# A decoder layer in one launch: context projections ahead of self-attention, layer norm inside their loop

### Which function is being tuned?

```python
def reference(x, ctx, mask, ...):
    # self-attention, 16 heads of 64, on layernorm(x)
    h = layernorm(x)
    q, k, v = h @ Wq.T, h @ Wk.T, h @ Wv.T            # inner width 1024
    q, k = l2norm(q) * q_scale, l2norm(k) * k_scale
    o = softmax(q @ k.T * 64 ** -0.5) @ v
    x = x + o @ Wo.T + bo
    # cross-attention, 16 heads of 32, keys and values from the context alone
    q, k, v = layernorm(x) @ w_q.T, ctx @ w_k.T, ctx @ w_v.T
    x = x + softmax(where(mask == 0, -1e9, q @ k.T / 32 ** 0.5)) @ v @ w_o.T
    # feed-forward with 64 units of 16 hidden values each
    return x + ffn(layernorm(x))
```

### Which lines change?

The stage of layer norm and the stage of context projections become one, `context_and_norm`, and it runs first. Each of its eight passes also handles two of the sixteen 128-token tiles of x: statistics, normalising, transposing, splitting. The eight PSUM banks are shared out anew: four for k, two for v (four before), two for the transposes. The squares of k get four buffers in place of two. Several buffers are laid over others. The first weights and the first context chunk are loaded and split in halves. Self-attention follows; in its last pair it loads Wo raw. The output projection splits Wo at its entry, in four parts, and splits w_q and w_o as well before its loop.

```diff
-        first_weights = top.enter_context(nc.sbuf_tensor("first_weights", [P, DC, D], F32))
-        first_context = top.enter_context(nc.sbuf_tensor("first_context", [P, DC, HALF], F32))
-        s_first_w, s_first_c = sem("first_w"), sem("first_c")
-
-        def load_first(sp):
-            sp.dma_start(first_weights[:], xwkvT[0].rearrange("(c q) e -> q c e", q=P)).then_inc(s_first_w, 16)
-            sp.dma_start(first_context[:], ctxT[0, 0].rearrange("(c q) t -> q c t", q=P)).then_inc(s_first_c, 16)
+        wo_raw = top.enter_context(nc.sbuf_tensor("wo_raw", [P, EC, D], F32))
 
...
         self_attention(nc, self_sem, x, wqkv, qk_scale, mask, mask_min, attnT_dram, rsum1_dram, ident, ones, ones_block, s_const,
-                       scratch, flags, flag[0], load_first)
+                       scratch, flags, flag[0], (ctxT, xwkvT, k2_dram, v2_dram, norm2_k), wo_xwqT, wo_raw)
...
-            wo_xwq = parts(weights, "wo_xwq", EC + DC)
-            context_projections(nc, sem, ctxT, xwkvT, k2_dram, v2_dram, ones_block, norm2_k, wo_xwqT, wo_xwq,
-                                (first_weights, s_first_w), (first_context, s_first_c))
-            output_projection(nc, sem, "b", attnT_dram, [w[:, 0:EC, :] for w in wo_xwq], bo, x, x1_dram,
-                              ident, query=([w[:, EC:, :] for w in wo_xwq], q2_dram, ones_block, norm2_q, xwoT, xwo))
+            wq = parts(weights, "xwq", DC)
+            output_projection(nc, sem, "b", attnT_dram, wo_raw, bo, x, x1_dram, ident,
+                              query=(wq, q2_dram, ones_block, norm2_q, ((wo_xwqT[EC * P:], wq), (xwoT, xwo))))
 
...
-        with ExitStack() as ctx:
-            tiles = T // P
-            NB = 4
-            xt = ctx.enter_context(nc.sbuf_tensor("ln_x", [P, tiles, D], F32))
...
+        context_and_norm(nc, sem, x, qk_scale, context, wo_raw, xnT_hi, xnT_lo, ident, ones, ones_block, s_const, flags,
+                         (load_weights, split_weights_high, split_weights_low))
...
-                load_first(sp)
+                sp.dma_start(wo_raw[:], wo_xwqT[0:EC * P].rearrange("(c q) e -> q c e", q=P)).then_inc(s_wo, 16)
...
+def context_and_norm(nc, sem, x, qk_scale, context, room, xnT_hi, xnT_lo, ident, ones, ones_block, s_const, flags, unit_weights):
...
+        w_raw = [sb(f"c_wraw{i}", [P, DC, D]) for i in range(2)]
+        c_raw = [room[:, i * DC:(i + 1) * DC, :] for i in range(2)]
+        xt = [w_raw[0][:, i * TILES:(i + 1) * TILES, :] for i in range(2)]
...
+        k_sq = sb("c_ksq", [P, GROUPS, HALF], F32R)
+        v_sb = w_raw[1]
...
+        k_ps = [ctx.enter_context(nc.psum_tensor(f"c_kps{i}", [P, HALF], F32)) for i in range(GROUPS)]
+        v_ps = [ctx.enter_context(nc.psum_tensor(f"c_vps{i}", [P, HALF], F32)) for i in range(2)]
+        x_ps = [ctx.enter_context(nc.psum_tensor(f"c_xps{i}", [P, HALF], F32)) for i in range(TILES)]
...
+            sp.dma_start(both_scales[:], qk_scale.rearrange("p q s -> q p s")).then_inc(s_scales, 16)
+            for k in range(2):
+                sp.dma_start(half(w_raw[0], k), rows(xwkvT[0], k)).then_inc(s_w[k], 16)
+                sp.dma_start(half(c_raw[0], k), rows(ctxT[0, 0], k)).then_inc(s_chalf[k], 16)
+            sp.dma_start(w_raw[1][:], xwkvT[1].rearrange("(c q) e -> q c e", q=P)).then_inc(s_w[2], 16)
             sp.dma_start(c_raw[1][:], ctxT[1, 0].rearrange("(c q) t -> q c t", q=P)).then_inc(s_raw[1], 16)
+            sp.wait_ge(s_whi, 2)
+            sp.wait_ge(s_wlo, 2)
+            for i in range(2):
+                load_tokens(i, i)
+            load_unit_weights(sp, 0)
             with sp.Fori(0, CH) as jc:
...
+            for k in range(2):
+                act.wait_ge(s_w[k], 16)
+                act.activation(half(w_hi[:, 0], k), half(w_raw[0], k), ACT.Copy).then_inc(s_whi, 1)
+                act.wait_ge(s_chalf[k], 16)
+                act.activation(half(c_hi[0], k), half(c_raw[0], k), ACT.Copy).then_inc(s_chi, 1)
+            act.nop().then_inc(s_hi, 1)
+            act.wait_ge(s_const, CONSTS)
+            act.activation(ones_block[:], blocks[:], ACT.Copy)
+            act.wait_ge(s_w[2], 16)
+            act.activation(w_hi[:, 1], w_raw[1][:], ACT.Copy).then_inc(s_whi, 1)
+            split_unit_high(act, 0)
             with act.Fori(0, CH) as jc:
...
                         act.wait_ge(s_mm, 8 * n + g + 17)
-                        act.activation(k_hi[:, g, :], ps[g][:], ACT.Copy).then_inc(s_khi, 1)
-                    for g in range(GROUPS):
-                        act.wait_ge(s_norm, GROUPS * n + g - 1 + GROUPS)
+                        act.activation(k_hi[:, g, :], k_ps[g][:], ACT.Copy).then_inc(s_khi, 1)
+                        act.wait_ge(s_norm, GROUPS * n + g + 1)
                         act.wait_ge(s_khi, GROUPS * n + g + 1)
-                        act.activation(k_sq[:, g % 2, :], words(k_hi[:, g, :]), ACT.Square).then_inc(s_ksq, 1)
+                        act.activation(k_sq[:, g, :], words(k_hi[:, g, :]), ACT.Square).then_inc(s_ksq, 1)
...
                     for t in range(4):
+                        if t == 2:
+                            for i in range(TILES):
+                                act.wait_ge(s_tr, TILES * n + TILES + i + 1)
+                                act.activation(xnT_hi[:, :, bass.ds(TILES * P * n + i * P, P)],
+                                               x_ps[i][:].rearrange("p (c t) -> p c t", c=DC), ACT.Copy).then_inc(s_xhi, 1)
                         act.wait_ge(s_mm, 8 * n + 4 + t + 17)
-                        act.activation(v_sb[:, t, :], ps[4 + t][:], ACT.Copy).then_inc(s_v, 1)
...
+            dve.wait_ge(s_whi, 3)
+            dve.tensor_tensor(w_lo[:, 1], w_raw[1][:], words(w_hi[:, 1]), ALU.subtract).then_inc(s_wlo, 1)
+            split_unit_low(dve, 0)
             with dve.Fori(0, CH) as jc:
                 for b in range(B):
                     n = B * jc + b
+
+                    def low_key(g):
+                        dve.wait_ge(s_khi, GROUPS * n + g + 1)
+                        dve.tensor_tensor(k_lo[:, g, :], k_ps[g][:], words(k_hi[:, g, :]), ALU.subtract).then_inc(s_klo, 1)
+
                     dve.wait_ge(s_hi, n + 2)
-                    dve.tensor_tensor(c_lo[1 - b][:], c_raw[1 - b][:], c_hi[1 - b][:].bitcast(F32),
-                                      ALU.subtract).then_inc(s_lo, 1)
+                    dve.tensor_tensor(c_lo[1 - b][:], c_raw[1 - b][:], words(c_hi[1 - b][:]), ALU.subtract).then_inc(s_lo, 1)
                     dve.wait_ge(s_kst, 128 * n + 128)
-                    for g in range(GROUPS):
-                        dve.wait_ge(s_khi, GROUPS * n + g + 1)
-                        dve.tensor_tensor(k_lo[:, g, :], ps[g][:], k_hi[:, g, :].bitcast(F32),
-                                          ALU.subtract).then_inc(s_klo, 1)
+                    dve.wait_ge(s_x[b], 16 * jc + 16)
+                    dve.wait_ge(s_xn, TILES * n + TILES)
+                    low_key(0)
+                    for i in range(TILES):
+                        dve.bn_stats(stats[:, i, :], xt[b][:, i, :]).then_inc(s_stat, 1)
+                    dve.wait_ge(s_stat, TILES * n + TILES)
+                    low_key(1)
+                    for i in range(TILES):
+                        dve.bn_aggr(mv[:, i, :], stats[:, i, :]).then_inc(s_aggr, 1)
+                    dve.wait_ge(s_aggr, TILES * n + TILES)
+                    dve.tensor_scalar(var[:], mv[:, :, 1], LN_EPS, None, ALU.add).then_inc(s_var, 1)
+                    low_key(2)
+                    dve.wait_ge(s_rstd, n + 1)
+                    dve.wait_ge(s_tr, TILES * n + TILES)
+                    for i in range(TILES):
+                        dve.tensor_scalar(xn[:, i, :], xt[b][:, i, :], mv[:, i, 0:1], rstd[:, i:i + 1],
+                                          ALU.subtract, ALU.mult).then_inc(s_xn, 1)
+                    low_key(3)
+                    for i in range(TILES):
+                        dve.wait_ge(s_xhi, TILES * n + i + 1)
+                        cols = bass.ds(TILES * P * n + i * P, P)
+                        dve.tensor_tensor(xnT_lo[:, :, cols], x_ps[i][:].rearrange("p (c t) -> p c t", c=DC),
+                                          words(xnT_hi[:, :, cols]), ALU.subtract).then_inc(s_xlo, 1)
                     for g in range(GROUPS):
                         dve.wait_ge(s_norm, GROUPS * n + g + 1 + GROUPS)
-                        dve.tensor_reduce(norm2_k[:, b, bass.ds(jc, 1), g], ps[g][:], AX_X, ALU.max).then_inc(s_top, 1)
-                    if b == 0:
-                        dve.wait_ge(s_ahi, jc + 1)
-                        dve.tensor_tensor(ahead[1][:, bass.ds(SHARE * jc, SHARE), :], ahead_raw[:],
-                                          words(ahead[0][:, bass.ds(SHARE * jc, SHARE), :]), ALU.subtract).then_inc(s_alo, 1)
+                        dve.tensor_reduce(norm2_k[:, b, bass.ds(jc, 1), g], k_ps[g][:], AX_X, ALU.max).then_inc(s_top, 1)
...
+                        if t == 0:
```

(199 more changed lines are left out.)

17 lines of the change are left out of this document (7 added, 10 removed).

### Where does the old version spend its time?

The page is one execution under the profiler, slowest core; times in us unless marked ns, Lnnn a source line. Parts: engine busy times, 40 slices in busy tenths (PEclk is TensorE's granted clock), DMA queues, the critical chain, the costliest instruction groups (busy, mean ns, idle before and its releaser), DMA issues. The chain is left out here.

```text
span 1984.8 us, 34358 instructions
## 1 busy us (share of the span) xinstructions
PE 1774.6 (89%) x13008; PEld 1066.5 (54%) x13008; DVE 1360.0 (69%) x1364; ACT 1087.9 (55%) x1365; POOL 145.4 (7%) x102
## 2 busy tenths in 40 slices
PE   4799999999999999949996998699999999999586
PEld 4666666666666666437775777233333333333364
DVE  6366666666666666733333554599999999999585
ACT  2355555555555555523333222588888888888233
POOL 1111111111111111000000120000000000000000
PEclk8899999999999999969998999799999999999797
DMA  3001111111111111335557352502202202200411
GB/s 128 11 22 59 43 59 42 58 42 58 42 58 42 58 42 59 107 138 192 185 185 237 99 199 75 218 7 93 96 7 97 93 7 96 92 9 10 137 62 64
DMA packets 89586, 165.24 MB, mean 83 GB/s; under 512 B 9648, under 2 KB 42928, under 8 KB 86384
## 3 DMA queue, kind: packets, MB, share of 16 engines
q1 hardware_dynamic: 89456, 163.50, 24.3%
HBM read 108.82 MB, written 54.66 MB: 82 GB/s over the span
## 5 line engine op out<-in xcount | busy, mean ns | idle before, releaser
L1460 ACT ACTIVATE d_p<-d_sc 128x1024 f32<-128x1024 f32 x512 | 497.2, 1023 | 95.2 <-PE d_sc L1374 91.5
L1485 DVE TENSOR_TENSOR d_acc<-d_acc,d_p 128x2048 f32<-128x2048 f32 x192 | 440.0, 2292 | 14.2 <-ACT d_p L1460 5.4
L578 ACT ACTIVATE probs<-sc_ps 128x1024 f32<-128x1024 f32 x256 | 248.6, 1022 | 108.7 <-PE sc_ps L480 89.1
L1387 PE MATMUL d_ops<-d_p,d_v 128*32 128x512 f32 x2048 | 273.6, 606 | 12.1 <-DVE d_o L1490 12.1
L491 PE MATMUL o_ps<-probs,qkv 128*64 128x512 f32 x1024 | 247.7, 605 | 0.0
L673 DVE TENSOR_TENSOR pacc<-pacc,probs 128x1024 f32<-128x1024 f32 x192 | 225.9, 1220 | 14.6 <-ACT probs L578 14.6
L453 PE MATMUL m_ps<-w_hi,xnT_hi 128*128 128x384 f32 x512 | 180.3, 352 | 20.9 <-DVE klo L658 8.5
L561 ACT ACTIVATE sq<-m_ps 128x256 f32<-128x256 f32 x128 | 49.3, 385 | 236.3 <-PE m_ps L455 236.3
L454 PE MATMUL m_ps<-w_lo,xnT_hi 128*128 128x384 f32 x512 | 173.9, 340 | 0.0
L455 PE MATMUL m_ps<-w_hi,xnT_lo 128*128 128x384 f32 x512 | 173.8, 340 | 0.0
L637 DVE TENSOR_REDUCE ss<-sq 128x8 f32<-128x512 f32 x64 | 43.8, 685 | 171.3 <-ACT qkv L562 171.3
(11 more groups left out here) (184 smaller groups left out, 2704.9 us busy)
## 6 DMA issues: line engine op xcount, KB each, us to landing
mask_sb<-mask SPq DMA_DIRECT2D x32, 512.0 KB, 4.6
r_bc<-rsum_dram SPq DMA_DIRECT2D x32, 256.0 KB, 3.9
attnT_dram<-o_sb SPq DMA_DIRECT2D x16, 512.0 KB, 3.1
k_dram<-c_khi SPq DMA_DIRECT2D x32, 256.0 KB, 2.8
k_dram<-c_klo SPq DMA_DIRECT2D x32, 256.0 KB, 3.0
v_dram<-c_v SPq DMA_DIRECT2D x32, 256.0 KB, 2.9
boraw<-attnT_dram SPq DMA_DIRECT2D x8, 1024.0 KB, 8.5
d_khi<-k_dram SPq DMA_DIRECT2D x8, 1024.0 KB, 5.6
```

The source lines that it names most:

```text
L578: act.activation(probs[j % 2][f][:], sc_ps[f][:], ACT.Exp, scale=DH ** -0.5).then_inc(s_pr, 1)
L1387: last = pe.matmul(o_ps[32 * h:32 * h + 32, :], v_sb[par][:, j, 32 * h:32 * h + 32], probs[s % NP][:, h * HALF:(h + 1) * HALF], start=(j = ...
L1460: act.activation(probs[s % NP][:, pair * 2 * HALF:(pair + 1) * 2 * HALF], sc_ps[group(par, s, pair) % NS][:], ACT.Exp, scale=DK ** -0.5).t ...
L1485: dve.tensor_tensor(acc[f][:], acc[f][:], probs[s % NP][:], ALU.add).then_inc(s_acc, 1)
```

### How long did it take before?

| what | value |
|---|---|
| median of 3 runs | 1999.77 us (1992.76 to 2004.16) |
| the profiled execution, own time | 1986.58 us |
| its span | 1984.8 us |
| mean granted TensorE clock | 0.959 of full speed |
| TensorE busy (PE) | 1774.6 us, 89% |
| VectorE busy (DVE) | 1360.0 us, 69% |
| ScalarE busy (ACT) | 1087.9 us, 55% |
| GpSimd busy (POOL) | 145.4 us, 7% |
| from the span's start to self-attention's first projection | 39.45 us |
| from there to the first context matmul | 833.41 us |
| from there to the output projection's first matmul | 208.72 us |

### Did it help?

The kernel now needs 1.6% less time.

The changed kernel takes 1965.97 us (median of 4 executions, 1959.92 to 1971.95), the kernel before 1998.84 us (median of 4, 1992.76 to 2004.16). The ratio is 0.9843, with a 95% interval from 0.9812 to 0.9875: faster by about 1.6%, or 33 us.

The account below looks back on a forecast made before the run. TensorE sets the time whenever it has work, so only its idle stretches pay: 84.2 us before, 14 + 7 + 32 + 9 + 7 = 69 after, 15 less, perhaps 3 more from square buffers; forecast 1982 us, range 1967 to 1998.

Parts of the forecast that it names:

- The direction: Whole kernel: faster by over 0.5% with chance 0.71, within 0.5% 0.20, slower 0.09.
- Handovers: TensorE's entries: first context matmul at about 14 us, context to self-attention about 7, self-attention to output projection about 32.
- Transposes: Context stage: 64 added transposes of x, 9 us at the rate of self-attention's identity matmuls.
- The first pass: Context loop's first pass: TensorE idles 7 us for 5.8 MB of queued loads and the splits of self-attention's first weights.
- The squares: Context loop: four square buffers instead of two may give 3 us more in eight passes.
- The way to end slower: Context loop: two v banks and layer norm make passes await evictions, 4 us each, 32 us, 2014 us; slower had chance 0.09.

### Why the prediction missed the size

The direction was forecast, and most of the cause. The time was forecast as 1982 us, with a range down to 1967 us; it came out at 1965.97 us, just under the range. The forecast saved 18 us (66 us of idle or added time where there had been 84), and 32.2 us were saved up to the output projection. The forecast let the change pay only through stretches in which TensorE has nothing to do; that step was incomplete, since the context loop itself became faster by more than the 3 us it allowed for the squares.

**The main cause.** Layer norm of x no longer has 39 us to itself at the start; it runs inside the context loop while TensorE multiplies. The first matmul that is no transpose starts at 13.22 us and not at 39.45, and the context matmuls with all 64 transposes among them take 193.36 us, where they took 192.49 without. With layer norm alone put back as a stage of its own, the new order kept, the kernel took 1990.49 us against 1994.68 us for the kernel before, and its output projection began 28.8 us later than in the changed kernel: nearly all of the gain was gone. The 3.4 us that this kernel keeps come from shorter passes of the context loop, 7.8 us in all, less the price of the new order.

**Handovers: right.** The forecast had 14 us to the first matmul, 7 between the context stage and self-attention, and 32 between self-attention and the output projection, with the split of Wo hidden behind the load of the attention output. The trace has 13.22, 6.52 and 31.05 us. The new order by itself does not save here: with layer norm as a stage of its own in front, the head and the two idle stretches take 87.9 us, where they took 84.2 before.

**Transposes: nearly right.** Nine us were forecast for 64 transposes. A pass of the context loop lasts 23.59 us with the transposes and 22.69 us when layer norm is a stage of its own, which is 7.2 us for eight passes. With the old handling of the squares it is 9.0 us (24.91 against 23.78 a pass).

**The first pass: too dear.** The forecast had 7 us of idle time, for a queue of loads and for splits ahead of the loop. The trace has 2.67 us: ScalarE did wait 5.82 us for the loads of self-attention's first weights and start the loop's work late, but TensorE had four parts of k and one of v to compute meanwhile.

**The squares: the term that was mis-sized most.** The squares of k are summed by four matmuls with a block of ones in each pass. Four buffers for them in place of two, with each square made right behind its part of k, were given 3 us. With the squares done as before, and nothing else, a pass lasts 1.32 us longer, 10.6 us in all; and with layer norm out of the loop a pass with the new squares lasts 22.69 us, against 23.78 before, 8.7 us in all (there the sharing of the banks differs too). The list of TensorE's waits of the kernel before has 3.9 us of idle time for it, 0.48 us a pass, which is near the 3 us. But that is only the part that no record covers. The kernel before, in its first pass:

```profile
891.28 0.63 PE L1262 MATMUL c_ps<-c_ksq,ones_block 128*128 128x512 f32 x2
892.39 1.02 PE L1262 MATMUL c_ps<-c_ksq,ones_block 128*128 128x512 f32 x2 [0.48 <-ACT c_ksq L1193]
893.25 0.40 PE L1253 MATMUL c_ps<-c_whi,c_hi 128*128 128x512 f32 x1
```

The first pair starts at 891.28, the second at 892.39. From the first of the four to the next projection matmul it is 1.97 us, and 0.94 us in the changed kernel, where the squares are ready: about 1 us a pass, twice the idle time in the list. So the context stage grew by 0.87 us where 13 were forecast, and this is the greater part of the 14 us by which the sum was short.

**The way to end slower** did not come. Fewer banks for v and a longer list of work for ScalarE and VectorE were to cost up to 4 us a pass; the pass became 0.19 us shorter, 23.59 us.

**Why the profiled executions differ by only 14.6 us.** In the output projection GpSimd adds the bias to a block of x while VectorE subtracts a pair of blocks. In the traced execution of the changed kernel VectorE was held up twice, each time with 8.83 us for a pair that takes 4.48 alone, and the stretch to cross-attention took 192.6 us instead of 178.8. It is not the change: a second execution of the kernel before, unchanged, was held up twice too, had a stretch of 192.2 us and took 2000.77 us. With the addition shrunk to one column, the two kernels took 1986.96 and 1953.74 us, 33.2 us apart, and the stretches were 178.5 and 179.5 us. Another 3.8 us lie behind that stretch, in a part that lasted from 721.4 to 728.2 us over seven traces of both kernels and their variants, for a reason that stays open. The first pair of profiles happened to be of a lucky execution of before, 1986.58 us, and an unlucky one of after, 1971.95 us. The medians of four differ by 32.9 us, in line with the 33.2; against the median of 19 later executions of the kernel before, 1994.68 us, it is 28.7.

### What carries over to other kernels?

Work that needs the vector engines and hardly any TensorE, at the head of a kernel, is best put into a loop that TensorE bounds, even if stages must be reordered for it; the reordering itself cost about 4 us here. Where a short matmul group waits for another engine, price the wait by the starts of the matmuls around it and not by the idle time in the list of waits: here the list had 0.48 us a pass, the starts about 1.0, and doing it the old way cost 1.32. Before two profiles are compared stage by stage, find out which stages vary between executions of one kernel; here one such stage hid 13.8 of the 32.2 us that the change had saved.

### What did the runs show of the hardware?

GpSimd's addition and VectorE's subtraction, each reading two tensors in SBUF, exclude each other for a whole instruction. GpSimd's addition takes about 4.6 us alone; VectorE's pair takes 4.48 us alone and 8.83 us when the addition slips in after its first half. When VectorE is ahead, the addition takes 6.41 to 6.77 us, and an addition of a single column, 0.19 us alone, takes 2.31 us:

```profile
1112.36 0.19 POOL L1626 TENSOR_TENSOR bres<-bres,bbias 128x1 f32<-128x1 f32 x1 [3.96 <-DMA bres<-x]
1143.68 2.31 POOL L1626 TENSOR_TENSOR bres<-bres,bbias 128x1 f32<-128x1 f32 x1 [4.12 <-DMA bres<-x]
```

(GpSimd's timeline in the kernel before with the addition shrunk to one column. The second of the two comes 2.22 us after the start of VectorE's pair.) This is what the Trainium skill states on its page "SBUF — State Buffer", section "SBUF: two separate sides": the port pair that both engines share is "an exclusive lock, not a bandwidth split", and it goes to whichever starts first. The traces agree: they show one engine standing still, and not both slowing down.

A few hundredths of a us decide who comes first. In the traces GpSimd became ready 1.89, 1.91, 1.94, 2.05, 2.10 and 2.15 us after the start of VectorE's pair where the pair was then held up, and 2.19, 2.28, 2.31 and 2.54 us after it where it was not; one subtraction lasts 2.28 us. GpSimd starts when its block of x has landed, so a small shift of one transfer is turned into 6 to 7 us for each chunk. About 4.3 us of it is VectorE's hold-up, by which TensorE's idle time grows from 1.21 to 5.56 us. The rest goes with the lower clock at which TensorE then works for a while: granted 0.50 from 1117.80 to 1121.00 us in the changed kernel, its matmuls 0.63 us long and not 0.39. The Trainium skill, page "TensorE: Matmul & The Clock Gate", Part 1, says that idle time brings the lower of the two clocks, 1.2 in place of 2.4 GHz; the granted clock and the durations in the trace agree.
